# A transformer layer with a mixture of experts: GpSimd drains, whole-tile transposes, reordered small copies, spread blank stores and a second norm of two VectorE passes

### What is the reference?

```python
mod = (silu(c) @ wmod).reshape(8, 6, 1, 256)
sa, ca, ga, sb, cb, gb = (mod[:, i] for i in range(6))
ga, gb = (sign(g) * max(abs(g), 0.25) for g in (ga, gb))
h = layernorm(x) * (1 + ca) + sa          # x: 8 x 512 x 256
x = x + ga * attn(h)
h = layernorm(x) * (1 + cb) + sb          # the second norm
x = x + gb * moe(h)                       # relu(rows @ w1[e]) @ w2[e], 256 -> 1024 -> 256
```

### What does the change do?

- GpSimd executes a `drain` ahead of its work in the last step, ahead of each expert, and ahead of the last expert's stores.
- The transpose of an expert's third tile reads all 128 partitions of `xg` and writes 128 columns of the bank, where it read 64 and wrote 64. VectorE sets the lower 64 partitions of that tile to zero once for each of the two buffers. The columns past 320 are not read.
- SyncE issues the three copies of the second half's maxima ahead of the query stack's second half (m = 2), where they stood ahead of the key stack's second half (m = 3).
- The ten stores of zeros into the expert rows (1030 KB each) are issued two in the prologue and one each at slots 7, 9, 11 and 13 of the steps first and 1, where they were issued three, four and three at slot 8. Each of the eight waits for the score product of the slot before.
- The second norm and its modulation become two passes of VectorE, `(x - mean) * (1 + cb)`, then `* rstd + sb`, four instructions of 128x256 each; the first pass doesn't wait for the inverse deviation. In the steps mid and last GpSimd made the two modulation passes, in epi VectorE did.

```diff
--- before.py
+++ after.py
@@ -338,7 +338,7 @@
             o_ready, ot_ready = sig("o_ready", 2), sig("o_t_ready", 2)
             ao_ready, x1_ready, x1_stored = sig("attn_out_ready", 2), sig("x1_ready", 2), sig("x1_stored", 1, 16)
             xres_in, modbc_in = sig("x_again_in", 1, 16), sig("mod_bc_in", 1, 16)
-            h2n_ready, h2_ready, h2t_ready = sig("h2_norm_ready", 2), sig("h2_ready", 2), sig("h2_t_ready", 2)
+            h2n_ready, h2_ready, h2t_ready = sig("h2_norm_ready", NT), sig("h2_ready", 2), sig("h2_t_ready", 2)
             lg_ready, lge_ready, oh_ready, slot_ready = sig("lg_ready", 1), sig("lg_exp_ready", 1), sig("onehot_ready", 1), sig("slot_ready", 1)
             scattered = sig("scattered", NT, 16)
             loc_ready = sig("loc_ready", 1)
@@ -364,7 +364,6 @@
             r_chain, lt_chain = sig("r_chain", 2 * NT), sig("lt_chain", 8)
             rmax_chain = sig("r_max_chain", NT)
             ln2_chain, route_chain = sig("ln2_chain", 2 * NT + 1), sig("route_chain", 13)
-            add_chain = sig("modulate_chain", 2)
 
             read_by = {"A.GQ": (gq_ready, 1), "A.GK": (gk_ready, 1), "A.GV": (gk_ready, 2), "C.RP": (remt_ready, 1),
                        "D.LG": (lg_ready, 1), "D.LOC": (loc_ready, 1)}
@@ -438,14 +437,6 @@
                 eng.wait_ge(xres_in.sem, xres_in.at(b, 1))
                 ns.tensor_tensor(x1[:, 2 * j:2 * j + 2, :], x1[:, 2 * j:2 * j + 2, :], h2[:, 2 * j:2 * j + 2, :],
                                  ALU.add).then_inc(x1_ready.sem, 1)
-
-            def modulate(eng, ns, b):
-                for j in range(2):
-                    eng.wait_ge(h2n_ready.sem, h2n_ready.at(b, j + 1))
-                    h = h2[:, 2 * j:2 * j + 2, :]
-                    ns.tensor_tensor(h, h, bc(mod_bc[:, 1:2, :], [P, 2, D]), ALU.mult).then_inc(add_chain.sem, 1)
-                    eng.wait_ge(add_chain.sem, add_chain.at(b, j + 1))
-                    ns.tensor_tensor(h, h, bc(mod_bc[:, 2:3, :], [P, 2, D]), ALU.add).then_inc(h2_ready.sem, 1)
 
             with nc.Block() as block:
 
@@ -942,7 +933,16 @@
                         norm_stats(dve, x1, b, ln2_chain, var2_ready)
 
                     def second_norm(b):
-                        norm_apply(dve, x1, h2, b, rstd2_ready, h2n_ready, 2)
+
+                        for t in range(NT):
+                            v.scalar_tensor_tensor(h2[:, t, :], x1[:, t, :], ln_mv[:, t, 0:1], mod_bc[:, 1, :], ALU.subtract, ALU.mult
+                                                   ).then_inc(h2n_ready.sem, 1)
+                        dve.wait_ge(rstd2_ready.sem, rstd2_ready.at(b, 1))
+                        for t in range(NT):
+                            dve.wait_ge(h2n_ready.sem, h2n_ready.at(b, t + 1))
+                            last = v.scalar_tensor_tensor(h2[:, t, :], h2[:, t, :], ln_rs[:, t:t + 1], mod_bc[:, 2, :], ALU.mult, ALU.add)
+                            if t % 2:
+                                last.then_inc(h2_ready.sem, 1)
 
                     def job_LG(job, b, p, j):
                         r = full(job)
@@ -1157,8 +1157,6 @@
                                 second_stats(s - 1)
                             if slot == NORM2 + 1 and kind != "mid":
                                 second_norm(s - 1)
-                                if kind == "epi":
-                                    modulate(dve, v, s - 1)
 
                     def tail(kind, s, c, slot):
                         b = norm_batch(kind, s, slot, NORM1 + 1)
@@ -1206,6 +1204,8 @@
                                                  bounds_check=SLOTS - 1, oob_is_err=False).then_inc(scattered.sem, 16)
 
                     def head(kind, s, c, slot):
+                        if slot == 0 and kind == "last":
+                            g.drain()
                         if slot == 0 and kind in ("mid", "last", "epi"):
                             add_latent(pool, g, s - 1, 1)
                         b = norm_batch(kind, s, slot, NORM1)
@@ -1215,8 +1215,6 @@
                             latent_prob(s, R_SUM[slot])
                         if slot == NORM2 and kind in ("mid", "last", "epi"):
                             inverse_deviation(pool, s - 1, var2_ready, rstd2_ready)
-                            if kind != "epi":
-                                modulate(pool, g, s - 1)
 
                     def prelude():
                         n = [0]
@@ -1321,7 +1319,7 @@
                             b, p = s + 1, 1 - c
                             if slot == 4:
                                 for m in range(4):
-                                    if m == 3 and kind != "pro":
+                                    if m == 2 and kind != "pro":
                                         max_beside_q(s, c, 1)
                                     fill_stack(b, p, m)
                             if slot == 8:
@@ -1334,11 +1332,10 @@
                                     sp.dma_start(mod_d.rearrange("b r (h d) -> (b r h) d", h=KD), mod_rows).then_inc(sem("mod_stored"), 16)
                                 if kind == "pro":
                                     sp.wait_ge(sem("zero_set"), 1)
-                                    zero_slots(sp, range(3))
-                                elif kind == "first":
-                                    zero_slots(sp, range(3, 7))
-                                elif is1(s):
-                                    zero_slots(sp, range(7, N_ZERO))
+                                    zero_slots(sp, range(2))
+                        if slot in (7, 9, 11, 13) and (kind == "first" or is1(s)):
+                            sp.wait_ge(s2_full.sem, s2_full.at(s, slot))
+                            zero_slots(sp, [2 + 4 * s + (slot - 7) // 2])
                         if kind in ("mid", "last", "epi"):
                             b, p = s - 1, 1 - c
                             if slot == 0:
@@ -1398,6 +1395,7 @@
             res_in, gb_in = ([esig(f"{name}{i}", per, 16) for i in range(2)] for name, per in (("residual_in", 3), ("gb_in", 3)))
             index_ready, token_ready = esig("gate_index_ready", 1), esig("token_index_ready", 1)
             last_added = sem("last_rows_added")
+            lower_blank = sem("lower_rows_blanked")
             y_out = [esig(f"y_out{i}", 3, 16) for i in range(2)]
             xs_e = xs_d.rearrange("(e s) d -> e s d", e=E)
 
@@ -1460,11 +1458,13 @@
                     def transpose_rows(j, p, e):
 
                         pe.wait_ge(xg_in[p].sem, xg_in[p].at(j, 3))
-                        if not (isinstance(e, int) and e == 0):
+                        if isinstance(e, int) and e == 0:
+                            pe.wait_ge(lower_blank, 2)
+                        else:
                             pe.wait_ge(xt_split.sem, xt_split.at(e - 1, KD))
                         for k in range(KD):
                             for i, (s0, n) in enumerate(ST):
-                                last = mm(XT[k][:, s0:s0 + n], xg[p][0:n, i, k * P:(k + 1) * P], ident[0:n, 0:n],
+                                last = mm(XT[k][:, s0:s0 + P], xg[p][:, i, k * P:(k + 1) * P], ident[:, :],
                                           start=True, stop=True, is_transpose=True)
                         last.then_inc(xt_full.sem, 1)
 
@@ -1626,6 +1626,8 @@
                                 dve.wait_ge(y_weighed.sem, y_weighed.at(e, i + 1))
                                 v.tensor_tensor(y_s[p][0:n, i, :], y_s[p][0:n, i, :], res[p][0:n, i, 0:D], ALU.add).then_inc(last_added, 1)
 
+                    for i in range(2):
+                        v.memset(xg[i][SR[2]:P, 2, :], 0.0).then_inc(lower_blank, 1)
                     for i in range(W1P):
                         split_w1(0, 0, i)
                     split_rows(0)
```

### What does the profiler show before the change?

One profiled execution on the slowest core, in us unless ns is written; L12 is line 12 of the kernel. 1 busy time (PEld: TensorE's weight loads), 2 busy tenths in 40 slices (PEclk: granted clock), 3 DMA queues, 4 the chain that ended last, 5 costly groups with the idle time before them and its releaser, 6 DMA issues. The chain is left out here.

```text
span 812.9 us, 22679 instructions
## 1 busy us (share of the span) xinstructions
PE 688.8 (85%) x9045; PEld 584.3 (72%) x9045; DVE 562.5 (69%) x1545; ACT 342.6 (42%) x722; POOL 348.0 (43%) x354
## 2 busy tenths in 40 slices
PE   4687879889889898999899875249999999999992
PEld 4465657657667677677677654249999999999992
DVE  6837657777978977888869574357667757765751
ACT  3203434344444443444445342046456546645630
POOL 3202014334335435343344343204766765676673
PEclk9858989899999999999999999569999999999996
DMA  8583794855335236144243236165676667566310
GB/s 220 158 186 91 189 189 123 202 150 145 109 127 145 89 126 185 57 141 140 101 119 91 102 131 200 56 205 169 217 216 205 225 200 224 185 225 202 99 61 26
DMA packets 98891, 122.57 MB, mean 151 GB/s; under 512 B 8813, under 2 KB 87752, under 8 KB 98802
## 3 DMA queue, kind: packets, MB, share of 16 engines
q1 hardware_dynamic: 92146, 103.42, 45.1%
q0 software_dynamic: 6656, 17.89, 6.0%
HBM read 64.31 MB, written 28.45 MB: 114 GB/s over the span
## 5 line engine op out<-in xcount | busy, mean ns | idle before, releaser
L807 ACT ACTIVATE p_t<-bank 128x512 f32<-128x512 f32 x128 | 76.4, 598 | 170.5 <-PE bank L644 170.5
L1590 DVE SCALAR_TENSOR_TENSOR h_l<-bank,h_h 128x320 fp32r<-128x320 f32 x128 | 62.6, 489 | 77.0 <-ACT h_h L1551 72.5
L1179 POOL TENSOR_TENSOR parts<-rest,parts 128x512 bf16<-128x512 f32 x32 | 37.2, 1164 | 116.0 <-DVE parts L871 116.0
L993 DVE TENSOR_REDUCE nmx<-bank 128x4 f32<-128x384 f32 x128 | 67.6, 553 | 25.0 <-PE bank L612 24.3
L1474 PE MATMUL bank<-h_h,w_h 128*128 128x320 f32 x256 | 80.7, 315 | 0.8 <-issue 0.4
L1474 PE MATMUL bank<-xt_h,w_h 128*128 128x320 f32 x256 | 79.9, 312 | 1.5 <-DVE xt_l L1585 1.5
L1474 PE MATMUL bank<-xt_h,w_l 128*128 128x320 f32 x256 | 79.7, 311 | 0.0
L1474 PE MATMUL bank<-xt_l,w_h 128*128 128x320 f32 x256 | 79.7, 311 | 0.0
L1474 PE MATMUL bank<-h_l,w_h 128*128 128x320 f32 x256 | 79.1, 309 | 0.0
L1474 PE MATMUL bank<-h_h,w_l 128*128 128x320 f32 x256 | 79.0, 309 | 0.0
L642 PE MATMUL bank<-mask_k,ident_b 128*128 128x512 bf16 x128 | 51.2, 400 | 22.8 <-DMA q_stack_or_weights<-mx_t 17.5
(11 more groups left out here) (232 smaller groups left out, 1921.9 us busy)
## 6 DMA issues: line engine op xcount, KB each, us to landing
q_stack_or_weights<-in_L_ffn_w SPq DMA_DIRECT2D x32, 1024.0 KB, 7.2
q_stack_or_weights<-parts SPq DMA_DIRECT2D x96, 128.0 KB
k_stack<-parts SPq DMA_DIRECT2D x96, 128.0 KB, 2.4
expert_in<-zero SPq DMA_DIRECT2D x10, 1030.0 KB, 13.0
residual<-expert_in SPq DMA_DIRECT2D x16, 259.0 KB
xin<-in_L_attn_x SPq DMA_DIRECT2D x8, 512.0 KB, 4.0
rows<-in_L_attn_x SPq DMA_DIRECT2D x8, 512.0 KB, 3.7
out_rows<-rows SPq DMA_DIRECT2D x8, 512.0 KB, 3.6
```

The lines of the kernel that those rows point to most:

```text
L807: nc.scalar.activation(p_t[slot % NPT][:, :], S2[slot % 2][:, :], ACT.Exp).then_inc(exp_ready.sem, 1)
L993: v.tensor_reduce(nmx[:, :, h], S1[n % 2][:, 0:NT * SEEN].rearrange("p (t j) -> p t j", t=NT), AX_X, ALU.max, negate=True).then_inc(s1_fre ...
L1179: g.tensor_tensor(parts[m][:, 2, :], rest[m % 2][:, :], parts[m][:, 1, :], ALU.subtract).then_inc(p3_ready.sem, 1)
L1590: v.scalar_tensor_tensor(h_l[:, m, :], UP[m % NU][:, 0:CAP], 0.0, h_h[:, m, :].bitcast(F32), ALU.max, ALU.subtract).then_inc(h_split.sem, 1)
```

### How fast was the old version?

| what | value |
|---|---|
| median of 3 runs | 817.65 us (810.78 to 817.96) |
| profiled execution, its own time | 814.6 us |
| span of the profile | 812.9 us |
| TensorE / VectorE / GpSimd busy, whole span | 688.8 / 562.5 / 348.0 us |
| TensorE busy, 300 to 360 us (attention part) | 54.90 of 60 us |
| VectorE busy, same stretch | 49.57 of 60 us |
| TensorE busy, 540 to 600 us | 58.80 of 60 us |
| TensorE busy, 600 to 780 us (experts), each 60 us | 60.00 us |
| TensorE busy, 480 to 540 us (last step's end, epi, change of part) | 25.70 of 60 us |
| TensorE waiting for the copies of the maxima, 100 to 500 us | 14.7 us in 7 waits |

### What was predicted before the run?

TensorE was taken to bound the experts, TensorE and VectorE in turns the middle steps. Gains of 7 + 2 + 2 + 2 + 2.5, about 15 us from 815 to 818 us, less a little for new waits: 804 us, range 796 to 812.

### Did it help?

Change in run time: +2.1%.

| | before | changed |
|---|---|---|
| median | 814.21 us (807.53 to 817.96, 4 runs) | 830.91 us (826.99 to 832.02, 4 runs) |
| ratio | | 1.0206, 95% interval 1.0119 to 1.0293 |
| span of the profile | 812.9 us | 828.2 us |

What follows compares the result with a forecast made beforehand.

Steps and rivals of the forecast that it cites:

- GpSimd's drains lie off the path: All of GpSimd's added drains: claimed to lie off the path, with no time counted for them in the sum.
- TensorE bounds the experts and never waits: Experts: TensorE bounds the kernel and never waits, so only its own pace counts.
- the case on the other side: `gk_bd` 1 us later per middle step, first scatter held several us, drains stretching experts' stores: near 822 us; slower 0.04.
- 0.44 us off each expert, 7 us in all: Experts: whole tiles bring six input transposes from 1.09 us to the results' 0.65 us, all on the path.
- a wait for `gk_bd`: Middle steps: TensorE's 2.25 us wait for the maxima's copies goes, but mostly moves to `gk_bd`, which VectorE writes.
- 0.3 us gained in each: Likeliest net gain in each of six middle steps, 2 us in all.
- the pessimistic end of what the prediction gave: Middle steps: 1 us lost in each, from a range reaching to 1.5 us gained.
- 2 us from the copies in the step first: Step first: it has no second norm, so earlier copies of the maxima should gain their full 2 us.
- nothing from the blank stores: First steps: spread blank stores help slightly but may delay the first scatter; counted as zero.
- the prediction's worry that they hold up the first scatter: Part of the slower case: the last blank store delays the first scatter by several us.
- 4.5 us for the new norm: Last: some 2 us of TensorE's 3.48 us wait for GpSimd's modulation go; epi: VectorE's passes shorten, 2.5 us less.
- the 15 forecast: Whole kernel: the sum of all gains, 7 + 2 + 2 + 2 + 2.5, about 15 us.

### Why was the prediction wrong?

It forecast 804 us, faster by over 1%. The kernel became slower by 2% (830.91 us, ratio 1.0206, 1.0119 to 1.0293).

**The main cause.** The step that failed is the sentence that GpSimd's drains lie off the path. Before, GpSimd had work for about 13.2 us of each expert's 15.92 us and stood 2.75 us waiting for VectorE's indices. A drain that comes right behind three indirect stores kept GpSimd 3.8 to 6.1 us in twelve experts and 1.5 us in the last two (4.5 us in the mean), until those stores had landed, and only then could it begin the next expert's gathers. That is more than the slack: an expert took GpSimd 18.4 us in the mean, against some 15.7 us that TensorE needs, and GpSimd became the bound of the part. The delay reached TensorE through VectorE, which works in order. VectorE waited for the residual rows, whose load waits for GpSimd's additions (25.2 us in 12 waits), and for the stores to land before it rewrote their indices (22.2 us in 11 waits). Behind these waits stand the low halves of the hidden rows that TensorE needs. The statement that TensorE bounds the experts and never waits fell with it: it waited for those low halves. The experts went from 259.9 to 286.5 us, 26.6 us more. With the drain ahead of each expert alone put into the kernel before, it took 833.59 us, ratio 1.0233 (1.0162 to 1.0304); with the changed kernel's expert drains taken out it took 808.16 us, ratio 0.9926 (0.9887 to 0.9965). And with the same number of drains standing behind the additions instead, it took 799.02 us, ratio 0.9832 (0.9758 to 0.9907), and the experts 256.9 us, as with none. So the place is what cost.

The slack was in the profile before: 2.75 us of wait for the indices on GpSimd, in every expert. I looked at which engine was waited for, found TensorE full, and stopped. An engine with 83% of its loop occupied (13.2 of 15.92) is off the path only for additions smaller than the rest. I had named drains that "stretch the chain of stores in the experts" in the case on the other side, without a price of their own, and gave slower 0.04.

**The transposes.** The prediction took 0.44 us off each expert, 7 us in all, by letting the six input transposes come to the 0.65 us of the results'. They did: 0.69 us of weight loads with whole tiles. But half was given back at once. The next product of TensorE needs the last low half of the hidden rows, and with the expert drains taken out TensorE stood 0.29 us ahead of it until VectorE had it. From the start of the transposes to that product it took 0.88 us against 1.09 before, 3.4 us in 16 experts, and the whole stretch fell by 3.0 us (259.9 to 256.9). The term was mis-sized because I asked what the transposes cost TensorE and not how early VectorE would be with what comes behind them.

**The middle steps.** That the wait for the copies of the row maxima would mostly turn into a wait for `gk_bd` was right: with the new norm TensorE waits 16.4 us in six steps for it. But the net was on the wrong side of zero. I had counted 0.3 us gained in each. The five steps took 283.6 to 285.7 us in the three kernels with the change's norm and copies and 278.3 and 282.0 us in the two with neither, which is about 0.9 us lost in a step, near the pessimistic end of what the prediction gave. With the change's copies and the old norm it was 278.2 us, so the norm alone lost about 1.3 us a step. These sizes are rough: the kernels of 278.3 and 282.0 us have the same program up to the experts. VectorE's eight instructions delay the matrix that TensorE waits for: 3.07 us from their start to the start of `gk_bd`, against 2.17 us.

**The first steps.** The prediction had 2 us from the copies in the step first and nothing from the blank stores. `gk_bd` of step 1 came at 142.1 to 145.7 us in four kernels with the change's copies and stores and at 150.3 and 151.9 us in two without, about 7 us earlier. Most of it was there one step sooner: `gk_bd` of the step first came at 82.9 to 85.9 us instead of 90.0 and 90.9. How much is the copies' and how much the stores' was not tried. The spread stores had a price of their own. In step 1 of the changed kernel SyncE issued the copies behind such stores, and TensorE still waited 7.5 us for them (5.2 us without the expert drains). GpSimd waited 8.9 us for the last stores ahead of its first scatter, where it had waited 0.9 us. So the prediction's worry that they hold up the first scatter came true on GpSimd; what TensorE lost by it was not tried.

**Last and epi.** I had 4.5 us for the new norm. From the sixth `gk_bd` to the first expert's product it took 108.3 us with the old norm and 104.7 to 105.9 with the new, about 3 us. The other 4 us of that stretch (112.3 before) came without the norm. About 2 us of them are a drain that was there already, at the end of the first part: it took 2.68 us in the kernel before and 0.71 us where the change's drain in the last step had gone ahead of it. The first load of the experts' rows, which follows it, came 5.2 us after GpSimd's last scatter (529.00 to 534.22) before and 3.3 us after it (526.98 to 530.29) in the changed kernel.

In sum: the change without its expert drains took 7.6 us off (815.76 to 808.16), about half of the 15 forecast; with them it added 16.7 us (814.21 to 830.91). The drains' cost in the experts was higher than that difference, as they took 7.6 us from the kernel's end (last section).

### What carries over to other kernels?

Price a wait that is added to a side engine against that engine's slack in its loop, not against the bound engine's share: here 4.5 us met 2.75 us, and the experts grew by 26.6 us. If a drain is wanted, put it where its engine's transfers have already landed and its slack covers it; the move of one line was worth about 32 us here (830.91 to 799.02). And a loop of indirect transfers without any drain left a drain of 7.9 us to the end of this kernel, where nothing covers it. And when work or a wait of the bound engine goes, look for the next wait behind it: here VectorE stood behind both gains.

### What did the runs show of the hardware?

**A drain of GpSimd behind indirect stores or gathers takes until they have landed.** The three store instructions end at 702.07 us in the trace of the changed kernel; the semaphore of the same stores released VectorE at 706.17, and the drain ended at 706.4. The drain stands in the trace as an instruction of its own. In the changed kernel and in the one before with a drain ahead of each expert, all 29 drains behind stores ended 0.28 to 0.29 us after the semaphore of the last store. Moved behind the additions, some 10 us after the stores, ten of 15 found everything landed and ended 0.56 to 0.57 us after GpSimd's last instruction. Ahead of the last two experts the stores had landed 1.1 us after the end of their instructions instead of 3.4 to 5.6 us, and the drain kept GpSimd 1.5 us. Which part of the transfer it waits for, the data or the bookkeeping, the runs don't say. The Trainium skill, "Perfetto Trace Analysis", section "DMA Instruction — SWDGE (GPSIMD)", says that the end of such an instruction in a profile is when its last descriptor has been made, and not when the data has moved; the trace agrees, with 4.1 us between the two.

**The kernel's end got shorter with drains in the loop**, which I had not expected. Every kernel here ends with a drain of GpSimd, and its length goes with the indirect transfers that GpSimd has issued since its drain before, though they have landed:

| kernel | last store instruction to the end of the span, us | last drain, us | indirect transfers since the drain before |
|---|---|---|---|
| before | 9.5 (803.43 to 812.9) | 7.89 | 96 |
| changed, no drains in the expert part | 9.4 (792.78 to 802.2) | 7.89 | 96 |
| the same with the old norm | 9.5 (790.70 to 800.2) | 7.89 | 96 |
| before, with a drain ahead of each expert | 2.3 (833.66 to 836.0) | 0.78 | 9 |
| changed | 1.8 (826.36 to 828.2) | 0.29 | 3 |
| changed, drains behind the additions | 1.8 (791.36 to 793.2) | 0.29 | 3 |

The instructions by line show it (ns min/median/max, start), in the kernel before and then in the changed one:

```profile
L450 POOLq DRAIN  x1: 2682/2682/2682, 531.3 to 531.3; - x1
L1416 POOLq DRAIN  x1: 7894/7894/7894, 804.8 to 804.8; - x1
```

```profile
L441 POOLq DRAIN  x1: 707/707/707, 529.3 to 529.3; - x1
L1414 POOLq DRAIN  x1: 293/293/293, 827.7 to 827.7; - x1
```

The drain at the end of the first part fits the same line: 2.68 us behind 32 scatters, and 0.71 us where the last step's drain had left 8. From 3 to 96 transfers it comes to about 0.08 us each (an estimate from these rows: 7.60 us for 93). So the drains in the loop took 7.6 us from the end piece by piece, which is most of why the kernel with moved drains is faster than the one with none; the last step's drain stands too early for it (9.4 us). What GpSimd does for each transfer was not found out.

**VectorE and GpSimd took turns in the way.** In the kernel before GpSimd's 128x512 addition took 3.10 us and its first gather 1.34 us. In the changed one, whose gathers came at VectorE's splits of w2, the addition took 1.31 and the first gather 3.55 us, and a split of VectorE beside the addition took 2.18 us instead of 0.69. GpSimd's work in a loop stayed about the same (13.2 and 13.7 us), so this was not the loss. The Trainium skill, "SBUF — State Buffer", section "SBUF: two separate sides", describes one pair of ports of the two engines that is held for a whole instruction while the other waits; the trace agrees, with these numbers.
